# A mixture-of-experts tail: one-hot products for the last expert, and five experts gathered instead of three

### What is the reference?

```python
# x: 1024 tokens of 128; 8 experts, each token goes to 2 of them; cap = 320 slots an expert
xn = layernorm(x) * ln_gamma + ln_beta
top_p, top_i = top_k(softmax(clip(xn @ Wr.T)), 2)
kept = rank < cap                       # rank of the slot within its expert, in token order
buf = zeros((8, cap, 128)).at[e_s, pos].set(xn[t_s], mode='drop')
g, u = split(einsum('ecd,efd->ecf', buf, W12))      # 512 each
y = einsum('ecf,edf->ecd', silu(g) * u, W3)
y_slot = y[e_s, pos] * (w_s * kept)
out = zeros((1024, 128)).at[t_s].add(y_slot)
return x + tanh(g_ffn[1]) * out
```

### What was edited?

The last expert's results no longer go through indirect adds. After the seven other experts' adds have landed, the output is loaded back; TensorE multiplies the last expert's weighted results (in two parts) by one-hot matrices of its slots' tokens, VectorE adds both parts to what was loaded, and plain stores write the sum to the same output. Experts 3 to 7 are gathered now, 15 gathers instead of 9, of which five come ahead of expert 0's adds and the others behind those of experts 0 to 5. The slot table's products run between the first two blocks of expert 0's `up`, its turning before the third block. Some arrays share room, and the semaphores of `w3` are shared by two experts each.

```diff
-ND = 5
+ND = 3
+HOT = 256
...
-            GATHERED = (0, 4, 7, 8, 9, 9, 9, 9, 9)
+            GATHERED = (5, 8, 10, 12, 13, 14, 15, 15, 15)
...
+            pool.wait_ge(slots_ready, 1)
+            gather(0, GATHERED[0])
-            for e in range(NE):
+            for e in range(NE - 1):
                 scatter(e)
                 gather(GATHERED[e], GATHERED[e + 1])
-            pool.wait_ge(added, 16 * len(SC) * NE)
+            pool.wait_ge(added, 16 * len(SC) * (NE - 1))
...
             sp.wait_ge(rows_out, 16 * NB)
+            sp.wait_ge(added, 16 * NC * (NE - 1))
+            for j in range(NB):
+                tiles = slice(j * TPB, (j + 1) * TPB)
+                sp.dma_start(back[:, tiles, :], out_tok[:, tiles, :]).then_inc(back_in[j // 2], 16)
+            for j in range(NB):
+                tiles = slice(j * TPB, (j + 1) * TPB)
+                sp.wait_ge(total_ready, j + 1)
+                sp.dma_start(out_tok[:, tiles, :], back[:, tiles, :]).then_inc(out_done, 16)
+            sp.wait_ge(out_done, 16 * NB)
...
                 for c in range(NF):
                     n = NF * e + c
+                    if e == 0 and c == 1:
+                        slots()
+                    if e == 0 and c == 2:
+                        turn_slots()
                     if c == 2 and 0 < e < NE - 1:
                         dispatch(e + 1) if e + 1 < ND else turn_rows(e + 1)
...
+            def combine_last():
+
+                for c, (_, m) in enumerate(SC):
+                    pe.wait_ge(ohT_ready, (c + 1) * (TOK // HOT))
+                    pe.wait_ge(yl7_ready, c + 1)
+                    rows = yhl[0:m, c, :, :].rearrange("p n d -> p (n d)")
+                    for i in range(NT):
+                        j, t = divmod(i, TPB)
+                        ins = pe.matmul(bank[j][:, t * 2 * P:(t + 1) * 2 * P], ohT[c][0:m, i * P:(i + 1) * P], rows,
+                                        start=(c == 0 and t == 0), stop=(c == NC - 1 and t == TPB - 1))
+                        if c == NC - 1 and t == TPB - 1:
+                            ins.then_inc(comb_psum, 1)
...
+            def add_last():
+
+                for j in range(NB):
+                    tiles = slice(j * TPB, (j + 1) * TPB)
+                    both = bank[j][:, 0:TPB * 2 * P].rearrange("p (t n d) -> p t n d", t=TPB, n=2)
+                    dve.wait_ge(back_in[j // 2], 32)
+                    dve.wait_ge(comb_psum, j + 1)
+                    link(dve.tensor_tensor(sum7[:, tiles, :], both[:, :, 0, :], back[:, tiles, :], ALU.add))
+                    dve.tensor_tensor(back[:, tiles, :], both[:, :, 1, :], sum7[:, tiles, :], ALU.add)\
+                        .then_inc(total_ready, 1)
```

More of the change, by code:

```diff
@@ L140, in build @@
         he = room[:, 0:2 * NF * CAP].rearrange("p (n c s) -> p n c s", n=2, c=NF)
-        xg = room[:, 2560:2560 + XG * 384].rearrange("p (n c d) -> p n c d", n=XG, c=3)
+        xg = keys[:, :, :].rearrange("p n d -> p (n d)")[:, 0:XG * 384].rearrange("p (n c d) -> p n c d", n=XG, c=3)
         ye = x1[:, 0:6, :].rearrange("p (n c) d -> p n c d", n=2)
@@ L217, in build @@
         onehot = h[:, :, :].rearrange("p c t -> p (c t)").bitcast(F16).rearrange("p (k i s) -> p k i s", k=TOPK, i=NT)
+        back, sum7 = x2, tq
+        tokrel = sb("tokrel", [P, NC, TOK // HOT])
         tokf = sb("tokf", [P, NC, NE])
@@ L235, in build @@
         place_e = rt("place_e", NT, NE)
+        oh_room, z_room = oh[:, :, :].rearrange("p i s -> p (i s)"), zhl[:, :, :, :].rearrange("p n i d -> p (n i d)")
+        ohT = (oh_room[:, 0:TOK], oh_room[:, TOK:2 * TOK], z_room[:, 0:TOK])
+        yhl = z_room[:, TOK:TOK + 2 * NC * P].rearrange("p (c n d) -> p c n d", c=NC, n=2)
+        yhl32 = yhl.bitcast(F32)
         rows_in, x_in, small_in, c32_in_s, c16_in_s, keys_in, wf_in, keysT_in, wqv_in = (
@@ L241, in build @@
         w12_in = [sem(f"w12_in{e}") for e in range(WR)]
-        w3_in = [sem(f"w3_in{e}") for e in range(NE)]
+        w3_in = [sem(f"w3_in{n}") for n in range(NE // 2)]
         var_ready = {k: sem(f"var_{k}") for k in sites}
@@ L283, in build @@
         added = sem("added")
+        yh7_ready, yl7_ready, ohT_ready, comb_psum, total_ready, out_done = (
+            sem(n) for n in ("yh7_ready", "yl7_ready", "ohT_ready", "comb_psum", "total_ready", "out_done"))
+        back_in = [sem(f"back_in{j}") for j in range(NB // 2)]
         zh_ready, zl_ready, oh_ready, slotT_ready, slots_turned = (
@@ L345, in _ @@
                     load_w12(e)
-                sp.dma_start(w3[:, e, :, :], w3_T[:, e, :, :]).then_inc(w3_in[e], 16)
+                sp.dma_start(w3[:, e, :, :], w3_T[:, e, :, :]).then_inc(w3_in[e // 2], 16)
             load_w12(WR)
@@ L469, in scatter @@
                     pool.wait_ge(added, 16 * len(SC) * e)
-                else:
-                    pool.wait_ge(slots_ready, 1)
                 for c, (_, m) in enumerate(SC):
@@ L673, in _ @@
                     act.activation(silu[:, n % 2, :], bank[2 * (n % 2)][:, 0:CAP], ACT.Silu).then_inc(silu_e, 1)
+                    if n == 0:
+                        act.wait_ge(slots_psum, 1)
+                        act.activation(slotT, SLOTS[0:3 * NE, 0:CAP], ACT.Copy).then_inc(slotT_ready, 1)
                     if 1 <= e < NE - 1:
@@ L682, in _ @@
                 if e == 0:
-                    act.wait_ge(slots_psum, 1)
-                    act.activation(slotT, SLOTS[0:3 * NE, 0:CAP], ACT.Copy).then_inc(slotT_ready, 1)
+                    take_xgT(1)
                     act.wait_ge(slots_ready, 1)
[L686 to L689, removed]
+                    take_y(0)
+            for c, (_, m) in enumerate(SC):
+                act.wait_ge(y_psum, NC * (NE - 1) + c + 1)
+                act.activation(yhl[0:m, c, 0, :], y_out(NE - 1, c), ACT.Copy, scale=ws[0:m, c, NE - 1:NE])\
+                    .then_inc(yh7_ready, 1)
         @block.tensor
@@ L1019, in down @@
             def down(e):
-                pe.wait_ge(w3_in[e], 16)
+                pe.wait_ge(w3_in[e // 2], 32)
                 if e >= 2:
@@ L1036, in down_first @@
             def down_first():
-                pe.wait_ge(w3_in[0], 16)
+                pe.wait_ge(w3_in[0], 32)
                 pe.wait_ge(hqT_ready, NB)
+                dispatch(1)
                 pe.wait_ge(h_e, NF)
[L1041 to L1044, removed]
+                for k in range(NC):
                     products(0, k, range(NF)).then_inc(y_psum, 1)
@@ L1059, in down_last @@
                 products(e, 2, range(NF)).then_inc(y_psum, 1)
+            def combine_last():
+                for c, (_, m) in enumerate(SC):
+                    pe.wait_ge(ohT_ready, (c + 1) * (TOK // HOT))
[7 more added lines that the diff above has]
+                            ins.then_inc(comb_psum, 1)
             dispatch(0)
             up(0)
-            slots()
             down_first()
@@ L1069, in _ @@
             down_last()
+            combine_last()
         @block.vector
@@ L1466, in _ @@
                                           mask16[:, :, :].rearrange(flat), ALU.add, ALU.mult))
-            hot_e(0, 0, NT)
             ranked = mark(dve.tensor_tensor(place[:, :, :, :].rearrange(byk),
@@ L1471, in _ @@
                                             chosen[:, :, :, :].rearrange(byk), ALU.mult))
+            hot_e(0, 0, NT)
+            after(ranked)
+            dve.tensor_reduce(pos[:, :, :], place[:, :, :, :], X, ALU.add).then_inc(pos_ready, 1)
             after(high)
             dve.tensor_tensor(vals[:, :, :, :, 2], wgt[:, :, :, :], vals[:, :, :, :, 1], ALU.subtract)
-            after(ranked)
-            dve.tensor_reduce(pos[:, :, :], place[:, :, :, :], X, ALU.add).then_inc(pos_ready, 1)
             dve.wait_ge(pos_ready, 1)
@@ L1497, in take_slots, with relative_tokens, hot_last, split_last @@
                 ins.then_inc(slots_ready, 1)
+            def relative_tokens():
+                for q in range(TOK // HOT):
+                    ins = dve.tensor_scalar(tokrel[:, :, q], tokf[:, :, NE - 1], 1.0 - q * HOT, None, ALU.add)
+                link(ins)
+            def hot_last(c):
+                m = SC[c][1]
+                for q in range(TOK // HOT):
+                    dve.tensor_scalar(ohT[c][0:m, q * HOT:(q + 1) * HOT], slot_no[0:m, 0:HOT], tokrel[0:m, c, q:q + 1],
+                                      None, ALU.is_equal).then_inc(ohT_ready, 1)
+            def split_last():
+                for c, (_, m) in enumerate(SC):
+                    dve.wait_ge(yh7_ready, c + 1)
+                    dve.scalar_tensor_tensor(yhl[0:m, c, 1, :], y_out(NE - 1, c), ws[0:m, c, NE - 1:NE],
+                                             yhl32[0:m, c, 0, :], ALU.mult, ALU.subtract).then_inc(yl7_ready, 1)
+            def add_last():
[7 more added lines that the diff above has]
+                        .then_inc(total_ready, 1)
             def split_xgT(e):
@@ L1503, in split_xgT @@
                     .then_inc(xl_ready, 1)
```

(19 more changed lines are left out.)

### What does the profiler show before the change?

The page is one execution under the profiler, slowest core; times in us unless marked ns, Lnnn a source line. Parts: engine busy times, 40 slices in busy tenths (PEclk is TensorE's granted clock), DMA queues, the critical chain, the costliest instruction groups (busy, mean ns, idle before and its releaser), DMA issues.

```text
span 199.5 us, 2975 instructions
## 1 busy us (share of the span) xinstructions
PE 154.1 (77%) x938; PEld 124.8 (63%) x938; DVE 126.1 (63%) x453; ACT 89.6 (45%) x225; POOL 82.8 (42%) x99
## 2 busy tenths in 40 slices
PE   0689798359109968899996858999999999999700
PEld 0346576342107536687874657799999998998600
DVE  3676877648889976646778598666957353472100
ACT  4343565457341054545543504246554595583300
POOL 1270853339034001102342100048787867665671
PEclk9999999966755975999999999999999999999975
DMA  4999910003300000001111100011434340312210
GB/s 118 312 296 334 402 56 0 2 0 105 105 0 3 0 3 0 0 0 30 53 52 32 52 0 0 0 16 22 143 32 142 33 117 10 33 13 20 26 13 0
DMA packets 13086, 12.83 MB, mean 64 GB/s; under 512 B 1908, under 2 KB 10752, under 8 KB 12944
## 3 DMA queue, kind: packets, MB, share of 16 engines
q1 hardware_dynamic: 9840, 11.21, 18.0%
q0 software_dynamic: 3232, 1.45, 6.6%
HBM read 10.65 MB, written 2.36 MB: 65 GB/s over the span
## 4 chain that ended last, share of the span: by engine, by line
PE 47%; DVE 23%; issue 11%; POOL 7%; DMA 5%; ACT 5%; SPq 0%; POOLq 0%; DVEq 0%; ACTq 0%
PE bank L725 7%; PE bank L696 7%; POOL out L474 6%; PE bank L981 6%; PE bank L1031 5%; DMA out<-x,idx_s 4%; PE bank L927 4%; PE bank L749 3%; PE bank L1004 2%; PE bank L1009 2%; PE bank L1005 2%; DVE h L1237 2%; PE bank L1015 2%; DVE am_h L1243 1%; PE bank L963 1%
## 5 line engine op out<-in xcount | busy, mean ns | idle before, releaser
L474 POOL DMA_INDIRECT out<-x,idx_s x24 | 36.9, 1537 | 30.9 <-issue 19.7
L1514 DVE TENSOR_TENSOR room<-bank,probsT 128x320 f32<-128x320 f32 x32 | 15.6, 487 | 15.2 <-ACT probsT L673 14.9
L1004 PE MATMUL bank<-xhl,whl 128*128 128x320 f32 x64 | 20.6, 330 | 1.1 <-ACT xhl L647 0.7
L1005 PE MATMUL bank<-xhl,whl 128*128 128x320 f32 x64 | 19.2, 308 | 0.0
L1031 PE MATMUL bank<-w,room 128*128 128x128 f32 (+1 forms) x144 | 18.9, 280 | 0.0
L1031 PEld LDWEIGHTS bank<-w,room 128*128 128x128 f32 (+1 forms) x144 | 16.9, 173 | 1.8 <-issue 1.0
L673 ACT ACTIVATE probsT<-bank 128x320 f32<-128x320 f32 x32 | 14.0, 437 | 6.2 <-PE bank L1009 5.3
L661 ACT ACTIVATE x<-bank,ws 128x128 f32<-128x128 f32 (+1 forms) x24 | 7.2, 360 | 18.8 <-PE bank L1031 13.8
L1009 PE MATMUL bank<-xhl,whl 128*128 128x320 f32 x64 | 14.7, 311 | 0.2 <-DVE xhl L1502 0.2
L981 PE MATMUL bank<-oh,zhl 128*128 128x320 f32 x80 | 12.8, 313 | 0.9 <-DVE oh L1461 0.9
L1004 PEld LDWEIGHTS bank<-xhl,whl 128*128 128x128 f32 x64 | 12.0, 188 | 2.4 <-DVE room L1514 1.0
(11 more groups left out here) (242 smaller groups left out, 360.9 us busy)
## 6 DMA issues: line engine op xcount, KB each, us to landing
w<-w_T SPq DMA_DIRECT2D x8, 512.0 KB, 3.6
w<-w_T SPq DMA_DIRECT2D x8, 256.0 KB, 9.5
keysT<-ctx_T SPq DMA_DIRECT2D x1, 1024.0 KB, 7.4
keys<-ctx_keys SPq DMA_DIRECT2D x1, 768.0 KB, 6.2
out<-x_wt SPq DMA_DIRECT2D x4, 128.0 KB, 1.8
z_rows<-z_a SPq DMA_DIRECT2D x4, 128.0 KB, 1.8
x<-x SPq DMA_DIRECT2D x1, 384.0 KB, 3.9
out<-x,idx_s POOLq DMA_INDIRECT x24, 3.1
```

The source lines that it names most:

```text
L474: pool.indirect_dma_start(out_rows, bass.IndirectOffsetOnAxis(ap=idx_s[0:m, c, e:e + 1], axis=0), ye[0:m, e % 2, c, :], None, bounds_check ...
L1004: pe.matmul(dst, whl[:, e % 2, 0, cols], xhl[:, e % 2, 0, :], start=True, stop=False)
L1005: pe.matmul(dst, whl[:, e % 2, 1, cols], xhl[:, e % 2, 0, :], start=False, stop=False)
L1514: dve.tensor_tensor(he[:, e % 2, c, :], bank[2 * (n % 2) + 1][:, 0:CAP], silu[:, n % 2, :], ALU.mult)\
```

### How long did it take before?

| what | value |
|---|---|
| time, median of 3 | 201.35 us (201.21 to 201.53) |
| the profiled execution: its own time | 201.32 us |
| its span | 199.5 us |
| busy: PE, DVE, ACT, POOL | 77%, 63%, 45%, 42% |
| indirect adds (L474), 24 of them | 36.9 us busy, 1,537 ns each |
| stores of x3 and of the normalised rows, from issue to landing | 1.8 us |
| slot table complete (last of its reductions, L1496) | 129.25 us |
| first indirect add begins on GpSimd | 130.67 us |

### Did it help?

The kernel now needs 4.4% more time.

| | before | after |
|---|---|---|
| time, median of 10 runs | 201.40 us (199.26 to 203.87) | 209.89 us (208.40 to 210.72) |
| ratio of times, with its 95% interval | 1 | 1.0436 (1.0397 to 1.0475) |
| profiled execution: its own time / its span | 201.32 / 199.5 us | 209.4 / 207.6 us |
| the product that ranks the tokens starts | 115.35 us | 114.23 us |
| from there to the first of expert 6's adds | 67.7 us | 78.7 us |

The kernel is 4.4% slower. The last three lines cut the span at two places that all kernels here have. What precedes the ranking product differs by a microsecond or more from execution to execution, so lengths from that product on tell more than times from the span's start.

A forecast was written before the change was run, and what follows sets the result against it. GpSimd's in-order queue was taken to set the end: rows turned 182.3, expert 6 done 5.5 later plus 2 for the clock (189.8), its adds landed 197.7, span end about 206.7, plus 1.8 over the span: 208.5 us, range 204.5 to 212.0.

The forecast's parts named there:

- The queue decides when the last gather comes: GpSimd's in-order queue: the last gather stands behind expert 5's adds (173.9 to 179.1) and lands near 182.3 us.
- The waits within the queue: GpSimd's queue up to expert 5's adds: "some waits" beside 15 adds at 1.86 and 14 gathers at 1.27 us.
- TensorE stands for some 10 us, so the products saved bring nothing: TensorE in mid expert 6, waiting for the last gather: some 10 us idle, cancelling about 3.5 us of products saved.
- Half the clock behind the gap, 2 us: TensorE behind its wait for the last gather: half the granted clock for a few us, about 2 us more.
- The tail: 15.4 us from expert 6's adds to the end: End of kernel: adds 5.3, landing 1.1, loading about 2, additions 3 (partly under loads), store 1.8, then 3.1 us.
- Without the standstill the shorter tail would win, at about 199 us: Other side: TensorE stands only a few us for the last gather, clock holds, about 199 us; chance of faster 0.04.

The follow-up runs named there:

- three experts gathered: Changed kernel with the gathers alone undone (nine gathers, experts 0 to 4 by one-hot products), early slot table and new tail kept: 201.41 us, ratio 1.0024.

### Why was the prediction right?

The change makes the kernel slower, by 4.4% (209.9 us against 201.4), because of one order in one queue: the last of fifteen gathers is issued behind the three indirect adds of expert 5, and TensorE needs its rows in the middle of expert 6. TensorE stood for 10.87 us there. With four of the gathers issued earlier (the last two behind expert 3's adds) and nothing else altered, the wait was gone and the kernel took 202.28 us, ratio to the kernel before 1.0076 instead of 1.0436. With the queue left as it is and the wait removed (expert 7 computed from other rows) it took 200.67 us, ratio 0.9967 (0.9929 to 1.0006). So the wait is nearly all of the cost; the number of gathers has a small part, told in the last point.

Point by point:

- *The queue decides when the last gather comes.* Right. It was forecast to land near 182.3 us, and TensorE turned the rows at 183.26. But the layer began 1.1 us earlier in the trace after, so the step was 2.1 us too short. The waits within the queue were the term mis-sized: about 1.2 us was allowed for them, and beyond the usual 0.3 between two transfers they came to 2.9 ahead of the first adds of experts 1, 2, 4 and 5, which is 1.7 of the 2.1. That the landing came within 1 us of the forecast is in part luck: the layer's earlier start hid half of the error.
- *TensorE stands for some 10 us, so the products saved bring nothing.* Right: 10.87 us. TensorE wanted the rows 2.1 us earlier than in the kernel before, counted from the product that ranks the tokens, and turned them 8.8 us later. The products saved didn't shorten the end with the wait gone either: with the four gathers earlier, TensorE's last expert ended early and VectorE waited 7.85 us for data loaded back.
- *Half the clock behind the gap, 2 us.* Right in kind; the size is open. In the 8.5 us behind the gap the granted clock averaged 0.63, with single products at 0.27 us, the lower level (1.2 GHz), against 0.15 us later. With products of constants on TensorE throughout the gap the clock stayed full, the stretch from the turning to the end of expert 6's `down` took 5.6 us instead of 8.4, and the trace was 2.5 to 2.6 us shorter. But the times in the same rounds, 207.66 to 209.69 us without these products and 206.66 to 208.70 with them, overlap, and so do the intervals of their ratios, so the clock's share of the time is not settled. The Trainium skill, page "TensorE: Matmul & The Clock Gate", section "Part 1: The HAM clock gate (the "warmup" mystery)", says that an idle array falls back to 1.2 GHz and that work brings 2.4 GHz back; the trace agrees with its 0.27 and 0.15 us.
- *The tail: 15.4 us from expert 6's adds to the end.* The sum was close (14.7 us), but by luck: its pieces weren't. The forecast had the additions follow the loads and end near 201.8; they waited for the last expert's own products until 202.1 and ended at 205.4. Against that, 4.9 us were allowed from the last addition to the end of the span and 2.2 were measured: the gap behind the last indirect add of the kernel before was taken over to plain stores, to which it doesn't belong. The two errors cancel nearly.
- *Without the standstill the shorter tail would win, at about 199 us.* This step failed. With the four gathers earlier and no standstill the kernel took 202.28 us, ratio to the kernel before 1.0076 (1.0040 to 1.0111). With the gathers alone undone, the early slot table and the new tail took 201.41 us, ratio 1.0024 (0.9983 to 1.0066). There the new tail saves only 1.3 us (1.5 with the four gathers earlier), since 4.5 us pass from the end of expert 6's last add on GpSimd to the first addition (189.58 to 194.09). And 1.4 us are lost ahead of it, a cost that was put at nothing: by the traces, TensorE waits 1.43 us for VectorE in expert 0, where the slot table's work was moved forward. With the four gathers earlier 2.1 us are lost ahead of the tail, because GpSimd's queue then runs without a pause up to the end of expert 4's adds and starts them 2.0 us later than in the kernel before and 1.4 later than in the changed one, counted from the product that ranks the tokens.

### What carries over to other kernels?

Where one in-order queue carries both what feeds an engine and what empties it, put the feeding transfers by the date at which they are needed, and check each one: here a gather behind expert 5's results came too late for expert 7, though an expert lies between them, and one behind expert 3's came in time. Before work is moved to a queue with time to spare, the latest date of each transfer has to be read against the timeline of the engine that wants it. And look behind the end of a gap on TensorE too: here the next stretch took 8.4 us in the traces at the lower clock, and 5.6 at the full one.

### What did the runs show of the hardware that was not expected?

- Adding in memory and reading the result back takes longer than the adds suggest. From the end of the third add on GpSimd to the first addition on what was loaded back it was 4.3 to 4.6 us in the three kernels whose additions waited for these loads and whose TensorE had no gap, though each load took only about 2.5 us from issue to landing. Of the rest, 1.2 us passed before the loads were issued (189.58 to 190.78 with three experts gathered), and about 0.5 because the first addition waits for two loads, issued 0.5 us apart. The Trainium skill, page "DMA: Bandwidth & Descriptors", section "🎯 Rules for kernel authors", asks to wait for an earlier accumulating transfer's semaphore before anything touches the same bytes; no run here left that wait out.
- Gathers and adds cost GpSimd nearly fixed times: by the profile of the changed kernel 1,015 ns on average for a gather (0.91 to 1.38 us) and 1,532 ns for an add (1.41 to 1.66 us), with 0.30 us between two of them. That made the queue countable in advance; only its waits were not.
